# A two-thread transformer kernel: layer norm 5 and q, k, v change threads, stacks in units, maxima in two parts, a new interleaving without warming products in the loop

## What was changed

- Layer norm 5 and q, k, v of layer 2 (`qkv2_pe`, `qkv2_act`, `qkv2_dve`) are run by the first thread at its end, in banks 0 to 2, and their bf16 parts and the values stay in tiles of the first thread until the second takes them up in the next turn. The masked copy of the values is made by GpSimd out of SBUF (`a2_pool`) instead of VectorE out of a bank. `att_ones_act` runs behind the stacks, not ahead of them.
- Stacks are made in units of one q and one k stack, and each unit waits for its own two evictions.
- A maximum goes into two bf16 parts, not three.
- `ORDER` has new lists for all three engines. In `WARM` the list of the loop, 118 entries with a sum of 196, becomes 115 zeros; that of the last stretch goes from a sum of 153 to 172, that of the first from 82 to 126.
- Waits on the item before are added in `x_pe`, `f0_dve` and `a1_dve`.

```diff
 WARM = {
-    "beside": [2, 6, 0, 5, 2, 5, 8, 2, 0, 1, 1, 6, 3, 8, ...],
+    "beside": [0, 0, 0, 0, 0, 0, 0, 0, 0, 0, 0, 0, 0, 0, ...],
...
-                pe.wait_ge(sem("x_passed"), at(before, "x_passed"))
+                pe.wait_ge(sem("a2_parts"), at(before, "a2_parts"))
+                pe.wait_ge(sem("a2_vt"), at(before, "a2_vt"))
...
+            if before is not None:
+                dve.wait_ge(sem("att_stK"), at(before, "att_stK", 8))
+                dve.wait_ge(sem("att_stQ"), at(before, "att_stQ", 8))
...
+        q2_part = [bf_view(w[9])[:, 0, :], bf_view(w[9])[:, 1, :], bf_view(w[10])[:, 0, :]]
+        k2_part = [bf_view(w[10])[:, 1, :], bf_view(w[11])[:, 0, :], bf_view(w[11])[:, 1, :]]
+        v2 = state[:].rearrange("p a b -> p (a b)")
+
+        def qkv2_pe(pe, it):
+            yield
+            pe.wait_ge(sem("ln_h1"), at(it, "ln_h1", 5))
+            nc.tensor.matmul(ps[0][:], wqkv2[:, 0:128], h, start=True, stop=True).then_inc(sem("a2_q"), 1)
+            nc.tensor.matmul(ps[1][:], wqkv2[:, 128:256], h, start=True, stop=True).then_inc(sem("a2_k"), 1)
...
+        def qkv2_act(act, it):
+            yield
+            act.wait_ge(sem("a2_v"), at(it, "a2_v"))
+            nc.scalar.activation(v2, ps[2][:], ACT.Copy).then_inc(sem("a2_vt"), 1)
...
             for b in range(4):
-                if b:
-                    yield from warm(it, 7, added=True)
...
+                for unit in range(2):
                     if b >= 1:
                         yield
-                        pe.wait_ge(sem("att_stA"), at(it, "att_stA", 8 * a + 2 * b))
-                        pe.wait_ge(sem("att_stD"), at(it, "att_stD", 8 * a + 2 * b))
+                        pe.wait_ge(sem("att_stA"), at(it, "att_stA", 8 * a + 2 * b - 1 + unit))
+                        pe.wait_ge(sem("att_stD"), at(it, "att_stD", 8 * a + 2 * b - 1 + unit))
                     for j in range(3):
-                        for which in range(2):
-                            stacked(which, b, j)
+                        stacked(0, b, unit, j)
+                        stacked(1, b, 1 - unit, j)
...
         def a2_pool(pool, it):
+            pool.wait_ge(sem("a2_vt"), at(it, "a2_vt"))
+            pool.wait_ge(sem("att_stQ"), at(it, "att_stQ", 1))
+            pool.sem_inc(sem("pool_waited"), 1)
+            for par in range(2):
+                i = nc.gpsimd.tensor_tensor(*masked_values(4, par, k("head8"), v2), ALU.mult)
+            i.then_inc(sem("a2_vc"), 1)
...
-                    for e in range(3):
+                    for e in range(2):
                         part = max_part[:, p % 2].rearrange("p i (h c) -> p h i c", h=2)[:, :, :, e]
                         ins = nc.vector.tensor_copy(part, rest)
-                        if e == 2:
+                        if e == 1:
                             ins.then_inc(sem("att_pm"), 1)
```

More of the change, by code:

```diff
@@ L157 @@
         PLACE[_name] += (_n,)
-STEPS = {"vector1": 69, "vector2": 140}
+STEPS = {"vector1": 74, "vector2": 111}
 WARM = {
[L165 to L174, removed]
@@ new lines @@
+    "beside": [0, 0, 0, 0, 0, 0, 0, 0, 0, 0, 0, 0, 0, 0, 0, 0, 0, 0, 0, 0, 0, 0, 0, 0, 0, 0, 0, 0, 0, 0, 0, 0, 0, 0, 0, 0, 0, 0, 0, 0, 0, 0, 0,
+               0, 0, 0, 0, 0, 0, 0, 0, 0, 0, 0, 0, 0, 0, 0, 0, 0, 0, 0, 0, 0, 0, 0, 0, 0, 0, 0, 0, 0, 0, 0, 0, 0, 0, 0, 0, 0, 0, 0, 0, 0, 0, 0,
+               0, 0, 0, 0, 0, 0, 0, 0, 0, 0, 0, 0, 0, 0, 0, 0, 0, 0, 0, 0, 0, 0, 0, 0, 0, 0, 0, 0, 0],
+    "alone": [4, 0, 0, 0, 0, 0, 0, 0, 3, 1, 0, 5, 4, 2, 1, 1, 0, 0, 0, 0, 0, 0, 1, 0, 2, 1, 0, 1, 2, 1, 1, 0, 0, 0, 2, 0, 0, 0, 2, 0, 0, 0, 1,
+              0, 1, 0, 0, 4, 1, 2, 1, 6, 2, 2, 1, 0, 0, 0, 0, 0, 3, 0, 4, 3, 3, 6, 1, 6, 7, 7, 7, 0, 0, 0, 0, 1, 0, 0, 3, 0, 0, 0, 0, 0, 0, 0,
+              0, 0, 1, 1, 0, 0, 0, 0, 0, 3, 6, 8, 8, 8, 0, 0, 0, 0, 3, 6, 2, 2, 2, 5, 0, 3, 3, 1, 4],
@@ L175 @@
+    "first": [1, 1, 0, 0, 0, 0, 0, 0, 0, 0, 0, 2, 0, 1, 0, 0, 0, 6, 2, 0, 1, 1, 1, 7, 0, 0, 2, 5, 0, 0, 0, 0, 0, 0, 0, 0, 0, 0, 0, 0, 0, 0, 0,
[3 rows of a table added]
 }
 ORDER = {
-    "tensor": [1, 1, 5, 1, 1, 1, 2, 3, 5, 1, 1, 1, 10, 1, 1, 2, 35, 1, 8, 1, 37, 1, 15, 1, 14, 1, 12, 1, 6, 1, 51, 1, 1, 1, 18, 1, 15, 1, 31, 1,
[4 rows of a table removed]
-    "scalar": [0, 1, 9, 7, 4, 1, 3, 1, 22, 2, 6, 1, 3, 1, 4, 4, 11, 1, 25, 1, 7, 1, 16, 1, 11, 1, 2, 1, 2, 1, 3, 1, 4, 1, 1, 1, 1, 4, 1, 3, 5,
-               1, 5, 1, 2, 1, 2, 1, 1, 1, 7, 1, 8, 1, 1, 1, 1, 1, 4, 1, 3, 1, 4, 3, 3, 1, 3, 1, 36, 1, 2, 1, 1, 2, 8, 7, 3, 1, 2, 3, 1, 1, 3, 2,
-               3, 1, 2, 2, 2],
@@ L188 @@
-    "vector": [1, 1, 3, 1, 4, 1, 1, 1, 6, 3, 1, 1, 4, 1, 2, 1, 2, 1, 2, 2, 16, 1, 13, 3, 2, 1, 11, 3, 7, 1, 6, 1, 1, 1, 11, 1, 1, 1, 1, 2, 1, 1,
[3 rows of a table removed]
+    "tensor": [0, 3, 3, 1, 14, 1, 4, 1, 73, 1, 20, 2, 9, 1, 2, 1, 28, 1, 39, 1, 18, 1, 5, 1, 31, 1, 9, 1, 3, 1, 17, 1, 13, 1, 7, 1, 16, 1, 6, 1,
+               6, 1, 1, 1, 6, 1, 11, 2, 1, 2, 2, 3, 4, 4, 4, 16, 5, 8, 8, 1, 2, 2, 5, 2, 2, 1, 3, 2, 7, 2, 2, 1, 4, 6, 8, 2, 16, 4, 4, 3, 11, 3,
+               5, 1, 4, 2, 3, 1, 5, 1, 7, 1, 15, 1, 31, 4, 20, 1, 1, 1, 30, 4, 2, 2, 6, 1, 4, 3, 5, 1, 3, 1, 2, 1, 2, 4, 1, 4, 4, 4, 3, 2, 9, 4,
+               3, 1, 2, 2, 2, 2],
@@ new lines @@
+    "scalar": [2, 4, 8, 1, 1, 3, 18, 1, 10, 1, 33, 1, 2, 1, 8, 2, 3, 3, 2, 2, 10, 1, 12, 1, 1, 1, 9, 2, 7, 1, 1, 3, 5, 3, 1, 4, 2, 1, 5, 1, 4,
+               3, 8, 6, 2, 2, 2, 1, 1, 1, 4, 1, 42, 1, 14, 1, 1, 2, 8, 7, 3, 1, 2, 4, 4, 2, 2, 2, 1, 1, 3, 7, 1, 1],
+    "vector": [3, 4, 21, 1, 11, 1, 2, 2, 9, 2, 1, 1, 8, 2, 2, 1, 2, 1, 11, 3, 10, 2, 2, 1, 3, 1, 6, 5, 4, 1, 6, 8, 2, 1, 3, 1, 34, 2, 6, 2, 16,
+               6, 4, 1, 4, 1, 12, 3, 1, 1, 2, 3, 5, 4, 5, 2, 10, 2, 2, 2, 2, 2, 2, 1, 1, 4, 1, 7, 14, 1, 1, 1, 3, 1, 5, 5, 14, 5, 10, 5, 2, 3,
+               1, 5, 2, 3, 7, 2, 8, 2, 4, 1, 2, 2, 2, 3, 1, 22, 8, 3, 13, 1, 3, 4, 2, 2, 4, 1, 4, 1, 8, 2, 7, 15],
@@ L317, in build @@
         rope_now = to_gather[:, :, 129:137]
-        x_fin = u[0]
+        x_fin = X2[:]
         flat2 = tiles2[:].rearrange("p a b -> p (a b)")
@@ L444, in ln_dve, with mod @@
             dve.wait_ge(sem(f"ln_h{th}"), at(it, f"ln_h{th}", n))
-        def mod(layer, j):
-            now = mod1_now if layer < 2 else mod2_now
-            i = 6 * (layer % 2) + j
+        def mod(layer, j, thread=2):
+            now = mod1_now if layer < 2 or thread == 1 else mod2_now
+            i = 6 * (layer if thread == 1 else layer % 2) + j
             return now[:, i:i + 1]
@@ L465, in x_dve @@
             yield
-            now = mods[:, 0:12, it:it + 1] if isinstance(it, int) else mods[:, 0:12, bass.ds(dve.snap(it[0] + it[1]), 1)]
+            now = mods[:, 0:14, it:it + 1] if isinstance(it, int) else mods[:, 0:14, bass.ds(dve.snap(it[0] + it[1]), 1)]
             nc.vector.tensor_copy(mod1_now[:].rearrange("p (a o) -> p a o", o=1), now).then_inc(sem("vector1"), 1)
@@ L1028, in a1_dve @@
             dve.wait_ge(sem("a1_dend"), at(it, "a1_dend"))
+            if before is not None:
+                dve.wait_ge(sem("a2_vc"), at(before, "a2_vc"))
             nc.vector.memset(state[:, 0, :], 0.0).then_inc(sem("vector1"), 1)
@@ L1283, in f1_dve, with qkv2_dve @@
             dve.wait_ge(sem("x_passed"), at(it, "x_passed"))
+        q2_part = [bf_view(w[9])[:, 0, :], bf_view(w[9])[:, 1, :], bf_view(w[10])[:, 0, :]]
[7 more added lines that the diff above has]
+            yield
+            nc.tensor.matmul(ps[2][:], onesb[0:96, :], bias_parts[:, 256:384].rearrange("p (o n) -> p o n", o=1).broadcast_to([96, NT, 128]),
+                             start=True, stop=False, skip_group_check=True)
+            for t in range(NT):
+                i = nc.tensor.matmul(ps[2][:, 128 * t:128 * t + 128], h[:, 128 * t:128 * t + 128], wqkv2[:, 256:384], start=False, stop=(t == NT - 1),
+                                     skip_group_check=True)
+            i.then_inc(sem("a2_v"), 1)
+        def qkv2_act(act, it):
+            yield
+            act.wait_ge(sem("a2_v"), at(it, "a2_v"))
+            nc.scalar.activation(v2, ps[2][:], ACT.Copy).then_inc(sem("a2_vt"), 1)
+        def qkv2_dve(dve, it):
+            yield
+            dve.wait_ge(sem("a2_q"), at(it, "a2_q"))
+            nc.vector.tensor_scalar(sq[:], ps[0][:], vec("bq2"), 1.0 / np.sqrt(8.0), ALU.add, ALU.mult)
+            yield
+            dve.wait_ge(sem("a2_k"), at(it, "a2_k"))
+            nc.vector.tensor_scalar(rstd[:], ps[1][:], vec("bk2"), None, ALU.add).then_inc(sem("vector1"), 1)
+            yield
+            dve.wait_ge(sem("vector1"), step(it, "vector1"))
+            yield from att_parts_dve(dve, it, "a2_parts", "vector1", q2_part, k2_part, sq[:], rstd[:])
         q_part = [bf_view(u[8])[:, 0, :], bf_view(u[8])[:, 1, :], bf_view(u[9])[:, 0, :]]
         k_part = [bf_view(u[10])[:, 0, :], bf_view(u[10])[:, 1, :], bf_view(u[11])[:, 0, :]]
-        parts = (q_part, k_part)
+        parts = ((q2_part, k2_part), (q_part, k_part))
```

(138 more changed lines are left out.)

39 lines of the change are left out of this document (22 added, 17 removed), and 10 rows, old and new, of tables (ORDER, WARM).

## The computation

```python
for l in range(4):
    sa, ca, ga, sb, cb, gb = modulation(l)        # per item and channel
    h = layernorm(x) * (1 + ca) + sa
    x = x + ga * attn[l](h)
    h = layernorm(x) * (1 + cb) + sb
    x = x + gb * ffn[l](h)
# attn[0]: linear attention     ffn[0]: expert choice over groups of 16 tokens
# attn[1]: a gated recurrence   ffn[1]: 8 experts, the best 2 of each token
# attn[2]: 16 heads of 8, causal softmax:
#     qkv = x @ w_qkv + b_qkv; a = softmax(q k^T / sqrt(8) + causal); out = (a v) @ w_out + b_out
# ffn[2]: 8 low-rank variants of one gated network, the best 2 of each token
# attn[3]: another layer norm, 8 heads of 16, full softmax, values of 128 channels, summed over heads
# ffn[3]: 63 selected tokens of an item pass through a small transformer block
```

## Where the time went without the edit

| what | before |
|---|---|
| time, median of 3 | 3041.31 us (3026.83 to 3043.81) |
| the profiled execution: its own time, its span | 3031.27 us, 3029.5 us |
| PE busy | 2609.6 us, 86% |
| PEld (weight loads) busy | 1264.1 us, 42% |
| DVE busy | 1923.7 us, 63% |
| ACT busy | 1132.4 us, 37% |
| POOL busy | 146.5 us, 5% |
| mean granted clock of TensorE | 0.927 |
| L382, warming products, PE | 353.0 us (x1277) and 63.6 us (x174) |
| chain that ended last | PE 67%, DVE 17%, issue 8%, ACT 6% |

### Profiler output for the unedited kernel

The page is one execution under the profiler, slowest core; times in us unless marked ns, Lnnn a source line. Parts: engine busy times, 40 slices in busy tenths (PEclk is TensorE's granted clock), DMA queues, the critical chain, the costliest instruction groups (busy, mean ns, idle before and its releaser), DMA issues.

```text
span 3029.5 us, 50729 instructions
## 1 busy us (share of the span) xinstructions
PE 2609.6 (86%) x16512; PEld 1264.1 (42%) x16721; DVE 1923.7 (63%) x4826; ACT 1132.4 (37%) x2316; POOL 146.5 (5%) x516
## 2 busy tenths in 40 slices
PE   2778998889998898989988898989989899988876
PEld 2443443535344353534435353443535343442324
DVE  3356567765766767765766757666576657676454
ACT  0223434344243334434243443434344343433231
POOL 0000100011000100001000100002000010002000
PEclk8869899999999999999998999999999999998897
DMA  5000000000000000000000000000000000000000
GB/s 194 4 1 4 2 14 1 5 5 15 0 2 9 1 15 1 1 8 15 1 2 5 5 15 1 1 9 1 15 1 1 5 15 1 2 4 1 14 1 4
DMA packets 19464, 30.49 MB, mean 10 GB/s; under 512 B 3366, under 2 KB 13555, under 8 KB 18548
## 3 DMA queue, kind: packets, MB, share of 16 engines
q1 hardware_dynamic: 19188, 27.01, 2.6%
HBM read 24.91 MB, written 2.10 MB: 9 GB/s over the span
## 4 chain that ended last, share of the span: by engine, by line
PE 67%; DVE 17%; issue 8%; ACT 6%; SPq 1%; DVEq 0%; DMA 0%; ACTq 0%; POOL 0%; POOLq 0%
PE bank L1435 9%; PE bank L382 7%; PE bank L1465 4%; PE bank L1412 3%; PE bank L1416 3%; PE bank L405 3%; PE bank L411 2%; PE bank L635 2%; PE bank L1673 2%; PE bank L1674 2%; DVE small L1552 1%; PE bank L759 1%; PE bank L1179 1%; PE bank L817 1%; PE bank L1367 1%
## 5 line engine op out<-in xcount | busy, mean ns | idle before, releaser
L1497 ACT ACTIVATE wide<-bank 128x512 f32<-128x512 f32 (+3 forms) x768 | 336.8, 488 | 382.9 <-PE bank L1416 381.4
L382 PE MATMUL bank<-stack_rows,identb 128*128 128x512 bf16 x1277 | 353.0, 403 | 10.7 <-issue 8.1
L1435 PE MATMUL bank<-wide 128*64 128x512 f32 (+3 forms) x1536 | 349.3, 533 | 11.6 <-POOL wide L1521 9.3
L1549 DVE CUSTOM_DVE_ANT_0 bank<-bank,const 128x128 f32<-128x128 f32 (+3 forms) x512 | 248.6, 507 | 154.9 <-PE bank L1465 147.3
L1465 PE MATMUL bank<-tiles 128*128 128x512 bf16 (+4 forms) x752 | 218.9, 351 | 91.4 <-ACT max_rows L1506 33.3
L1521 POOL TENSOR_SCALAR_AFFINE_SELECT wide<-wide 128x128 f32<-128x128 f32 x512 | 146.3, 293 | 2663.0 <-ACT wide L1497 2656.5
L1552 DVE TENSOR_REDUCE small<-bank 128x1 f32<-128x512 f32 x256 | 166.6, 685 | 68.8 <-remote 38.8
L382 PEld LDWEIGHTS bank<-stack_rows,identb 128*128 128x128 bf16 x1371 | 137.0, 105 | 172.0 <-issue 64.5
L1412 PE MATMUL bank<-tiles 64*128 64x256 bf16 (+2 forms) x738 | 173.0, 339 | 9.1 <-ACT wide L1497 4.8
L1465 PEld LDWEIGHTS bank<-tiles 64*128 64x128 bf16 (+1 forms) x768 | 60.4, 96 | 275.0 <-issue 92.6
L438 DVE TENSOR_TENSOR sq<-bank,rstd 128x256 f32<-128x256 f32 x144 | 60.6, 421 | 160.3 <-ACT rstd L431 160.3
(11 more groups left out here) (476 smaller groups left out, 4657.2 us busy)
## 6 DMA issues: line engine op xcount, KB each, us to landing
wide<-in_L_ffn_attention_mask SPq DMA_DIRECT2D x8, 1024.0 KB, 5.3
f<-in_L_ffn_f SPq DMA_DIRECT2D x1, 2048.0 KB
f<-in_f_down SPq DMA_DIRECT2D x1, 2048.0 KB
x_tok<-in_L_attn_x SPq DMA_DIRECT2D x8, 256.0 KB, 2.9
out<-tiles SPq DMA_DIRECT2D x8, 256.0 KB, 2.8
tiles<-in_f_raw SPq DMA_DIRECT2D x1, 1728.0 KB
tiles<-in_stack_const SPq DMA_DIRECT2D x1, 1536.0 KB
wide<-in_wmod SPq DMA_DIRECT2D x1, 1536.0 KB
```

The lines of the kernel that those rows point to most:

```text
L382: nc.tensor.matmul(ps[bank][:], (zerosb if added else identb)[:], stack_rows[:, 0, 0, :], start=not added, stop=not added, skip_group_chec ...
L1435: nc.tensor.matmul(ps[7][64 * half:64 * half + 64, o:T], values[:, c:c + 64], exps[:, (2 * v + half) % 8, o:T], start=v % (steps // 2) == ...
L1497: nc.scalar.activation(exps[:, e % 8, o:T], ps[T_BANK[half]][:, o:T], ACT.Exp).then_inc(sem("att_exp"), 1)
L1549: nc.vector.tensor_tensor_reduce(ps[S_BANK[half]][:, 0:L], ps[S_BANK[half]][:, 0:L], k("causal")[:, T - L:T], 1.0, -3.0e38, ALU.add, ALU.m ...
```

## Timing with the edit

Run time went up by 1.3%.

The kernel after took 3073.96 us (3069.07 to 3075.22, 4 runs) against 3037.16 us of the kernel before (3026.83 to 3043.81, 4 runs). The ratio is 1.013, with a 95% interval of 1.0093 to 1.0166, so the change made the kernel 1.3% slower. The range forecast ended at 3040 us.

What follows compares the result with a forecast made beforehand. The prediction took the loop's seven turns of about 351 us as the bound: 20 + 5 + 2 + 2 - 11 = 18 us a turn, 126 us in seven, plus 10 us at the ends, 3041 - 136 = 2905 us, between 2800 and 3040.

Steps and rivals of the forecast that it cites:

- What bounds the kernel: The whole kernel: the loop sets the time, seven turns of about 351 us, TensorE executing 317 us in each.
- the ends: First and last stretch, with second-thread work moved into the first and more warming placed: 10 us less.
- The clock term: TensorE in the loop: without warming the granted clock falls from 0.95 to about 0.91, costing 11 us a turn.
- removed products on the chain: Loop turns: all 196 warming products go, and 20 of their 27 us on the chain of waits are gained.
- What the products took from the chain: Chain of waits in a loop turn: warming products of L382 take 7.6%, about 27 us.
- The moved piece: Layer norm 5 and q, k, v, 16 us at the second thread's start: 5 us a turn gained by overlap.
- The whole rest of the change: Loop turns: 5 us from moved work, 2 us from two-part maxima, 2 us from stacks in units and new order.
- The way to slower: Loop: clock at 0.86 or lower, half-speed chain products, threads meeting at other waits; turn 358 us, about 3090 us; slower 0.15.

Runs made afterwards that it cites:

- the halved list: The kernel after with each entry of the old loop list of warming products halved and rounded down, 76 products a turn: 3102.44 us.

## Looking back

### Why the prediction was wrong

**The main cause.** The kernel became 1.3% slower because its turns run without warming products in their waits: the 196 of each turn of the loop were taken out, and none were placed for the new order. TensorE's granted clock in the turns fell from 0.95 to 0.84, and the real products of a turn took 304 us instead of 267 to 277. Taken out of the kernel before with nothing else changed, they cost 62 us (3035 to 3097 us), and the other parts of the change then give back 23 us (3097 to 3074 us). With 74 products set ahead of waits in the new kernel it took 3032 us, level with the kernel before. The 62 and the 23 hold in this order only. Taken the other way round, the other parts of the change with the old list kept cost 76 us (3035 to 3111 us), and leaving that list out gains 38 us. A list and an order act together, and no split of the 37 us between them is the right one.

**What bounds the kernel: right.** The forecast took the seven turns of the loop as what sets the time, and the loss lies there: six turns are 39.3 us longer, while the two ends nearly cancel (+15.9 us up to the first store, the loop's first turn among it, and -17.4 us behind the last turn). The forecast had counted 10 us as gained at the ends.

**The clock term: the step that failed.** The forecast let the clock fall from 0.95 to 0.91 when the warming products go, and priced the fall of 4 hundredths as 4% of 270 us, 11 us a turn. The clock fell by 11 hundredths, to 0.84. The way of pricing held: 11% of 270 us are 30 us, and the real products of the kernel before without warming took 24 to 34 us more (267.2 to 277.0 us with it, 301.5 us without). The forecast credited 20 us for removed products on the chain and set 11 us against it, 9 us gained. 20 less 30 would have been 10 us lost, and that kernel's turns were 10 us longer (350.7 to 360.7 us). So close a match is partly luck, since no run measured the 20 us by themselves.

**Why the clock was forecast too high.** It was drawn from the busy share of whole stretches: 72% busy had gone with 0.76 and 76% with 0.86, so some 83% should go with 0.91. The runs show that the share doesn't tell the clock: after, TensorE is busy for 304.0 of 357.3 us, 85%, at 0.84, a lower clock than the stretch with 76% had.

**What the products took from the chain: near.** The forecast read 27 us a turn for one turn; over six turns the chain gave them about 26 us. With the old list put back into the new kernel they took 32 us of a turn's chain, and made the real products 19 to 27 us shorter. The two sides nearly cancel, which is why so little decides on the sign.

**The moved piece and the rest: too much was credited.** Layer norm 5, q, k, v and their parts took 16 us at the start of a turn before. The forecast said that little else runs beside them, but the trace has the next item's transposes from 610.22 us and its first layer norm inside these 16 us. It counted 5 us as gained, because the first thread could cover them. The piece came to lie partly open at the turn's end instead: the next item's first product waits for the last cast with 4.95 us of TensorE idle, where it had not waited before, and with 4.1 us of VectorE work added to the piece that wait grew to 8.51 us and the kernel by 40 us. The whole rest of the change (the split, units of stacks, two-part maxima, the new order) brought 3.4 us a turn, 360.7 to 357.3 us, where 9 us had been counted. How the 3.4 us divide among them is not shown. With the clock term at 30 us and the rest at 3.4 us, the forecast's own sum gives 6.6 us lost a turn, which is what was measured (350.7 to 357.3 us).

**The way to slower: near in size, shown in part.** The forecast gave slower a chance of 0.15 and named as its strongest way a clock of 0.86 or lower, a turn of 358 us and 3090 us; the clock was 0.84, the turn 357.3 us and the time 3074 us. Its first half, products at half speed, is what the runs show. Of its second half, that the threads meet at other waits, they show the 4.95 us at the turn's end and no more.

**Rivals tried on the way.** That the products only stood in the way is refuted for the old order by the kernel before without them (62 us slower); for the new order and the old list it is true, since that list made the new kernel 38 us slower than none. That the number of products is what counts is refuted twice: 76 of them from the halved list gave 3102 us and 74 ahead of waits 3032 us, and the old list read backwards cost the old kernel 179 us.

### What to carry to other kernels

A product that only keeps TensorE's clock up has a gain (real products elsewhere run faster) and a price (the chain runs through it). Both must be read from the trace, by the chain's share of its line and by the busy time of the real products, and neither from the number of products. Such a list belongs to one order of the instructions; whoever moves work should try to place it anew ahead of the waits that the new trace shows, before keeping or dropping it: here both the old list (3111 us) and none (3074 us) were worse than 74 products placed so (3032 us). And a piece of work moved across a turn's edge is gained only if something stands beside it there: read what the next turn's first instruction waits for.

### What the runs showed of the hardware

A busy TensorE can stay at the lower clock. It was busy for all of 9 us at a granted clock of 0.50, and for 19.72 of 20 us at a mean of 0.76, in these windows of the kernel after:

```profile
1110.00:1130.00 20.00, 19.72 (x59) 11.85 (x59) 10.16 (x16) 4.82 (x8) 0.00 (x0) 0.76 0.00 0
...
1203.00:1212.00 9.00, 9.00 (x180) 5.25 (x179) 6.20 (x14) 3.48 (x8) 0.00 (x0) 0.50 0.01 4
```

In the second window 160 of the 180 products are small ones (64 partitions by 32 columns, L818). In the first, most of a group of 32 products of 128 partitions by 32 columns runs, at the end of layer 0's feed-forward block (L653); they took 398 ns on average in the turns after and 266 ns before. So the busy share of a stretch doesn't tell its clock.

What restores the clock in one place need not do so in another. 74 products brought the experts' products back from 913 to 599 ns, but behind the stacks of layer 3 the clock stayed at 0.50. Why is open.

One program's executions differ in clock and time together. Of thirteen executions of the kernel before, the fastest took 3016.38 us at a mean granted clock of 0.935 and the slowest 3049.84 us at 0.917. Which of the two causes the other no run here shows.
